# Sparse-attention and feed-forward block: score products shared at the start, PSUM-fed products and a VectorE norm at the end

## The edit

In the first pair, GpSimd makes the score products of sequence 0's last chunk (two offsets) and of sequence 1's middle chunk (four offsets). For that TensorE computes the queries a second time into `ff_ps`, ScalarE copies them with the bias to SBUF (`keep_queries`, into `attT`), and sequence 1's queries go to `at_ps[0]`, so that they need not wait for sequence 0's. In the last pair the moved value products read PSUM as `value_direct` does. For the last pair, the final norm and residual move from ScalarE and GpSimd to VectorE; GpSimd keeps the root.

```diff
         def value_direct(par, s, n):
-            w = WINDOWS.index((n, OFFS[n] // NJ))
-            return nc.vector.tensor_tensor(
-                pv[s][:, n, :, :].rearrange("p j (h d) -> p j h d", d=DH),
+            for js, blocks, jt, w in value_pieces(n):
+                done = nc.vector.tensor_tensor(
+                    pv[s][:, n, js:js + blocks, :].rearrange("p j (h d) -> p j h d", d=DH),
...
-        def value_single(eng, par, s, n):
+        def value_single(par, s, n):
...
@@ sync, last stores
-                sp.wait_ge(out_ready, nth((last, 1), s))
+                sp.wait_ge(out_last, s + 1)
@@ gpsimd, begin
+                first_score_products(0, 2)
+                first_score_products(1, 1)
                 coef1(second)
...
+            def first_score_products(s, chunk):
+                pool.wait_ge(q_kept, s + 1)
+                pool.wait_ge(k_ready, nth(first, s))
+                for n in QK_CHUNKS[chunk]:
+                    a = OFFS[n] // NJ
+                    last = nc.gpsimd.tensor_tensor(qk[s][:, n, :, a:P], attT[s][:, :, a:P], k_sb[s][:, :, 0:P - a], ALU.mult)
+                last.then_inc(qk_pool, 1)
+            def last_scale4(s):
+                pool.wait_ge(mv_ready["ln4"], nth(eighth, s))
+                scale("ln4", nth(eighth, s), slice(s, s + 1), mv["ln4"][:, s:s + 1, :, 1], eps4_col).then_inc(coef_ready["ln4"], 1)
@@ gpsimd, end
-                coef4(eighth, 0)
-                coef4(eighth, 1)
-                residual2(eighth, 0)
-                residual2(eighth, 1)
+                last_scale4(0)
+                last_scale4(1)
@@ vector, begin
                 score_products(first, 0, 1)
-                score_products(first, 0, 2)
-                score_products(first, 0, 0)
+                score_products(first, 0, 0, steps=2)
                 statistics_x(second, 0)
-                score_products(first, 1, 1)
                 score_products(first, 1, 2)
-                score_products(first, 1, 0)
+                score_products(first, 1, 0, steps=2)
                 statistics_x(second, 1)
@@ vector, last pair
             def value_products_moved(s, n):
-                dve.wait_ge(probT_ready, nth(eighth, s))
-                value_single(nc.vector, 1, s, PV_POOL[n]).then_inc(pv_dve[s], 1)
+                dve.wait_ge(probT_ready, nth(eighth, 1))
+                value_direct(1, s, PV_POOL[n]).then_inc(pv_dve[s], 1)
+            def last_subtract_mean(s):
+                dve.wait_ge(mv_ready["ln4"], nth(eighth, s))
+                dve.wait_ge(out_ready, nth(seventh, s))
+                for j in range(NJ):
+                    last = nc.vector.tensor_scalar(un[s][:, j, :], u[s][:, j, :], mv["ln4"][:, s, j, 0:1], None, ALU.subtract)
+                last.then_inc(un_last, 1)
+            def last_residual2(s):
+                dve.wait_ge(un_last, s + 1)
+                dve.wait_ge(coef_ready["ln4"], nth(eighth, s))
+                dve.wait_ge(out_free[1], 16 * (PAIRS // 2))
+                for j in range(NJ):
+                    last = nc.vector.scalar_tensor_tensor(o_sb[1][:, s, j, :], un[s][:, j, :], rstd["ln4"][:, s, j:j + 1],
+                                                          x1[1][s][:, j, :], ALU.mult, ALU.add)
+                last.then_inc(out_last, 1)
@@ vector, end
                 statistics_u(eighth, 0)
+                last_subtract_mean(0)
+                last_residual2(0)
                 gate(eighth, 1)
                 statistics_u(eighth, 1)
+                last_subtract_mean(1)
+                last_residual2(1)
@@ scalar
+            def keep_queries(s):
+                act.wait_ge(q_copied, s + 1)
+                nc.scalar.activation(attT[s][:, :, :], ff_ps[:, :, :], ACT.Identity, bias=b_col[:, 0:1]).then_inc(q_kept, 1)
...
                 keys(first, 0)
+                keep_queries(0)
                 transposed_x(first, 1)
                 keep_x(first)
                 keys(first, 1)
+                keep_queries(1)
                 values(first, 0)
...
-                normalize_ffn(eighth, 0)
-                normalize_ffn(eighth, 1)
@@ tensor, begin
+            def copy_queries(s):
+                if s:
+                    pe.wait_ge(q_kept, 1)
+                nc.tensor.matmul(ff_ps[:, :, :], w_qkv[:, 0:C], xnT[s][:, :, :], start=True, stop=True).then_inc(q_copied, 1)
             def transpose_ffn_weights():
                 pe.wait_ge(wffn_loaded, 48)
+                pe.wait_ge(q_kept, 2)
...
                 transpose_x(first, 1)
+                copy_queries(0)
                 keep_clock(free, 2)
                 keys(first, 1)
+                queries(first, 1)
+                copy_queries(1)
                 transpose_ffn_weights()
                 pe.wait_ge(pool_const, 6)
                 scores(first, 0, 1, 1)
                 pe.wait_ge(k_ready, nth(first, 1))
                 values(first, 0)
-                keep_clock(free, 8)
-                pe.wait_ge(qk_ready[0], count(first, len(QK_CHUNKS), len(QK_CHUNKS)))
-                queries(first, 1)
+                keep_clock(free, 2)
                 scores(first, 0, 0, 3)
-                keep_clock(free, 7)
-                scores(first, 1, 1, 1)
+                scores(first, 0, 2, 0)
                 pe.wait_ge(v_ready, nth(first, 0))
                 values(first, 1)
-                scores(first, 0, 2, 2)
-                scores(first, 1, 2, 2)
-                keep_clock(free, 3)
-                scores(first, 1, 0, 3, final=True)
+                scores(first, 1, 2, 1)
+                keep_clock(free, 8)
+                scores(first, 1, 0, 3)
+                scores(first, 1, 1, 0, final=True)
                 keep_clock(free, 27)
...
-                keep_clock(free, 12)
+                keep_clock(free, 13)
                 transpose_x1(eighth, 0)
```

More of the change, by code:

```diff
@@ L120, in attention_ffn_block @@
         LN = ("ln1", "ln2", "ln3", "ln4")
+        moving = ("ln1", "ln2", "ln4")
         stat = {n: sb(f"{n}_stat", [P, 2, NJ, 6]) for n in ("ln1", "ln4")}
@@ L148, in attention_ffn_block @@
         ident_step = sem("ident_step")
+        un_last, out_last = sem("un_last"), sem("out_last")
+        q_copied, q_kept, qk_pool = sem("q_copied"), sem("q_kept"), sem("qk_pool")
         veps_ready = {n: sem(f"{n}_veps_ready") for n in LN}
@@ L221, in value_direct @@
         def value_direct(par, s, n):
-            w = WINDOWS.index((n, OFFS[n] // NJ))
-            return nc.vector.tensor_tensor(
-                pv[s][:, n, :, :].rearrange("p j (h d) -> p j h d", d=DH),
-                sc_ps[:, w, :].rearrange("p (j s h) -> p j s h", s=2, h=H)[:, :, s, :].unsqueeze(3)
-                .broadcast_to([P, NJ, H, DH]),
-                v_sb[par][s][:, :].rearrange("p (j h d) -> p j h d", h=H, d=DH), ALU.mult)
-        def value_single(eng, par, s, n):
-            for js, blocks, jt, w in value_pieces(n):
-                last = eng.tensor_tensor(
+            for js, blocks, jt, w in value_pieces(n):
+                done = nc.vector.tensor_tensor(
+                    pv[s][:, n, js:js + blocks, :].rearrange("p j (h d) -> p j h d", d=DH),
+                    sc_ps[:, w, :].rearrange("p (j s h) -> p j s h", s=2, h=H)[:, jt:jt + blocks, s, :].unsqueeze(3)
+                    .broadcast_to([P, blocks, H, DH]),
+                    v_sb[par][s][:, js * C:(js + blocks) * C].rearrange("p (j h d) -> p j h d", h=H, d=DH), ALU.mult)
+            return done
+        def value_single(par, s, n):
+            for js, blocks, jt, w in value_pieces(n):
+                last = nc.gpsimd.tensor_tensor(
                     pv[s][:, n, js:js + blocks, :].rearrange("p j (h d) -> p (j h) d", d=DH),
@@ L404, in value_products @@
                 pool.wait_ge(probT_ready, nth(pair, s))
-                value_single(nc.gpsimd, par, s, PV_POOL[n]).then_inc(pv_pool[s], 1)
+                value_single(par, s, PV_POOL[n]).then_inc(pv_pool[s], 1)
             def residual2(pair, s):
@@ L553, in statistics_x, with score_products @@
                 stats("ln1", pair, s, lambda j: x_sb[par][:, s, j, :])
-            def score_products(pair, s, chunk):
+            def score_products(pair, s, chunk, steps=1):
                 dve.wait_ge(q_done, nth(pair, s))
                 dve.wait_ge(k_ready, nth(pair, s))
+                source = at_ps[0] if pair is first and s else q_ps
                 for n in QK_CHUNKS[chunk]:
@@ L568, in score_products @@
                         last = nc.vector.scalar_tensor_tensor(
-                            qk[s][:, n, jt, pt], q_ps[:, jt, pt], b_col[:, 0:1], k_sb[s][:, js, ps],
+                            qk[s][:, n, jt, pt], source[:, jt, pt], b_col[:, 0:1], k_sb[s][:, js, ps],
                             ALU.add, ALU.mult)
-                last.then_inc(qk_ready[s], 1)
+                last.then_inc(qk_ready[s], steps)
             def subtract_max(pair, h):
@@ L698, in prepare_ffn_weights @@
```

(15 more changed lines are left out.)

## The program it belongs to

```python
x = x + layernorm(attention(layernorm(x)) @ W_proj + b_proj)
# attention: softmax over s in {t, t-1, t-2, ..., t-256} of q[t].k[s]/sqrt(8), times v[s]
n = layernorm(x); prev = shift_by_one_token(n)
r = sigmoid((mu_r*n + (1-mu_r)*prev) @ W_r.T)
k = relu((mu_k*n + (1-mu_k)*prev) @ W_k.T) ** 2
x = x + layernorm(r * (k @ W_v.T))
```

## Where the time went without the edit

| | before |
|---|---|
| time, median of 3 runs | 322.27 us (322.26 to 324.1) |
| profiled execution: its time, its span | 324.12 us, 322.3 us |
| busy: PE, DVE, ACT, POOL | 92%, 83%, 67%, 69% |
| granted TensorE clock, mean of the span | 0.987 |
| granted clock in the slices from 282 to 290 us and from 314 to 322 us | 0.7, 0.6 |
| last pair, 28 later transposes on TensorE from 291.67 us on | 3.22 us |
| chain that ended last: PE, ACT, DVE, POOL | 56%, 19%, 14%, 4% |

### One profiled run, no edit

How to read it: one execution, slowest core, us unless ns; L and a number is a source line. 1 busy time by engine, 2 the same in 40 slices (tenths; PEclk the granted TensorE clock), 3 DMA queues, 4 the chain that set the end, 5 groups by cost and what they waited for, 6 DMA issues and landing times.

```text
span 322.3 us, 6704 instructions
## 1 busy us (share of the span) xinstructions
PE 296.7 (92%) x2265; PEld 233.3 (72%) x2265; DVE 268.4 (83%) x709; ACT 215.4 (67%) x607; POOL 222.5 (69%) x329
## 2 busy tenths in 40 slices
PE   7899999999999999899999999999989998969870
PEld 7467885688758885778668875888577866969760
DVE  5899999979997999799997999799979898792240
ACT  1322635886788587868787678858786879218882
POOL 6103695499858996699659975899669965645535
PEclk9999999999999999999999999999999999979996
DMA  6210012000310030101210031001010101000011
GB/s 175 87 67 0 3 66 67 1 2 0 132 65 2 2 111 21 65 0 65 65 65 0 0 130 65 0 0 65 3 63 0 65 0 67 0 0 2 1 68 66
DMA packets 7219, 13.35 MB, mean 41 GB/s; under 512 B 1312, under 2 KB 2080, under 8 KB 7200
## 3 DMA queue, kind: packets, MB, share of 16 engines
q1 hardware_dynamic: 5216, 8.85, 7.8%
q10 hardware_dynamic: 1984, 4.26, 3.6%
HBM read 4.72 MB, written 4.19 MB: 28 GB/s over the span
## 4 chain that ended last, share of the span: by engine, by line
PE 56%; ACT 19%; DVE 14%; POOL 4%; issue 3%; DVEq 2%; DMA 1%; POOLq 0%; ACTq 0%
PE at_ps L946 19%; PE sc_ps L930 10%; DVE pv L224 7%; ACT xn L784 4%; PE xk_ps L912 4%; ACT xn L703 4%; PE q_ps L917 4%; PE at_ps L971 4%; PE at_ps L977 3%; ACT prob L737 3%; PE xk_ps L922 3%; PE ff_ps L998 2%; DVEq L540 2%; DVE pv L233 2%; ACT kact L763 2%
## 5 line engine op out<-in xcount | busy, mean ns | idle before, releaser
L568 DVE SCALAR_TENSOR_TENSOR qk<-q_ps,b_col,k_sb 128x384 f32<-128x384 f32 (+5 forms) x192 | 102.9, 610 | 4.4 <-PE q_ps L917 4.1
L233 POOL TENSOR_TENSOR pv<-probT,v_sb 128x512 f32<-128x512 f32 (+3 forms) x118 | 99.1, 875 | 7.5 <-ACT probT L741 7.5
L946 PEld LDWEIGHTS at_ps<-ident,pv 128*128 128x128 f32 x640 | 73.2, 143 | 16.7 <-issue 8.5
L946 PE MATMUL at_ps<-ident,pv 128*128 128x128 f32 x640 | 79.6, 277 | 3.2 <-DVE pv L224 2.7
L376 POOL TENSOR_TENSOR ln_rstd<-ln_var,minus_half 128x4 f32<-128x4 f32 x16 | 16.2, 1015 | 37.2 <-ACT xn L784 37.2
L224 DVE TENSOR_TENSOR pv<-sc_ps,v_sb 128x512 f32<-128x512 f32 x64 | 39.1, 682 | 0.7 <-PE sc_ps L939 0.7
L930 PE MATMUL sc_ps<-qk,head_sum 128*32 128x512 f32 (+1 forms) x384 | 38.3, 526 | 0.1
L768 ACT ACTIVATE attT<-at_ps,b_col 128x512 f32<-128x512 f32 x16 | 11.0, 689 | 29.8 <-PE at_ps L946 29.5
L616 DVE SCALAR_TENSOR_TENSOR u<-th,ff_ps 128x512 f32<-128x512 f32 x16 | 11.0, 686 | 22.5 <-ACT th L757 15.6
L983 PE MATMUL xk_ps<-wr_cur,xe 128*128 128x128 f32 x128 | 25.4, 280 | 3.8 <-ACT v_sb L732 3.8
L321 POOL TENSOR_TENSOR ln_rstd<-ln_veps,minus_half 128x4 f32<-128x4 f32 (+1 forms) x23 | 27.6, 1199 | 1.8
(11 more groups left out here) (102 smaller groups left out, 588.9 us busy)
## 6 DMA issues: line engine op xcount, KB each, us to landing
x_sb<-in_L_attn_x SPq DMA_DIRECT2D x16, 256.0 KB, 2.8
x_res<-x_sb ACTq DMA_DIRECT2D x8, 512.0 KB, 2.9
out<-o_sb SPq DMA_DIRECT2D x7, 512.0 KB, 2.8
out<-o_sb SPq DMA_DIRECT2D x2, 256.0 KB, 2.0
w_qkv<-in_L_attn_W_qkv SPq DMA_DIRECT2D x1, 192.0 KB, 3.9
w_proj<-in_L_attn_W_proj SPq DMA_DIRECT2D x1, 64.0 KB, 5.5
bp_all<-in_L_attn_b_proj ACTq DMA_DIRECT2D x1, 64.0 KB, 5.6
w_ffn<-in_L_ffn_W_r SPq DMA_DIRECT2D x1, 64.0 KB, 4.4
```

Of the source, the lines that this page charges most:

```text
L233: last = eng.tensor_tensor(pv[s][:, n, js:js + blocks, :].rearrange("p j (h d) -> p (j h) d", d=DH), probT[s][:, w, jt * H:(jt + blocks) * ...
L568: last = nc.vector.scalar_tensor_tensor(qk[s][:, n, jt, pt], q_ps[:, jt, pt], b_col[:, 0:1], k_sb[s][:, js, ps], ALU.add, ALU.mult)
L946: done = nc.tensor.matmul(at_ps[s][:, jt, :], pv[s][:, m, js, :], ident2[:, P - a:2 * P - a], start=opens and jt == 0, stop=closes and jt ...
```

## Measured

Faster: a run takes 1.5% less time than it did.

| | before | after |
|---|---|---|
| time, median of 4 runs each | 323.19 us (322.26 to 325.26) | 318.51 us (318.46 to 318.54) |
| ratio after / before, 95% interval | | 0.9849 [0.9804, 0.9894] |
| profiled execution: time, span | 324.12, 322.3 us | 318.46, 316.7 us |
| granted TensorE clock, mean of the span | 0.987 | 0.993 |
| busy: PE, DVE, ACT, POOL | 92%, 83%, 67%, 69% | 93%, 84%, 67%, 71% |

The time of the kernel before goes with its mean granted clock: of 18 runs taken beside the experiments, eight took 322.31 to 322.65 us at 0.992 or 0.993, nine 323.84 to 324.12 us at 0.986 to 0.988 (the profiled execution, 324.12 us at 0.987, is like these), and one 325.40 us at 0.978. The four runs of the changed kernel lie within 0.08 us.

The account below looks back on a forecast made before the run. Each place had its own bound: VectorE's moved products holding up TensorE, the ScalarE-GpSimd chain at the end, TensorE's queue in the first pair. 322.27 - 4.1 - 1.8 + 1.1 = 317.5 us, range 315.6 to 319.8.

Parts of the forecast that it names:

- the three places: Last pair's weighted values, 4.1 us gained; end of the kernel, 1.8 us gained; first pair, 1.1 us lost.
- the largest term: Last pair: moved products reading PSUM remove TensorE's wait and most of the slow 1.7 us, 4.1 us together.
- The moved products were slow because of GpSimd: Last pair: VectorE's three products from SBUF beside GpSimd take 5.80 us; reading PSUM, about 2 us.
- The size of that term, 4.1 us: Last pair: TensorE's 2.68 us wait and most of 1.7 us of slow transposes go.
- The clock as a second cost behind the wait: Last pair: TensorE's 24 transposes after the wait take 4.51 us at a lowered clock, against about 2.8.
- the forecast's 0.7: Last pair: granted clock given for TensorE's 24 transposes behind the wait, which take 4.51 us.
- The end, 1.8 us: Last norm and residual: one fused VectorE pass saves 2.2 us, 0.4 given back at the last gate.
- The first pair, a loss of 1.1 us: First pair: TensorE's queue waits until 18.5 us, then 10 us in a row; softmax near 28.5, not 27.46 us.
- The way to a slower kernel: First pair: GpSimd's score products slow VectorE's, softmax some 5.5 us later, about 324 us; slower by over 1%: 0.03.

## Looking back

### Why the prediction came out 1 us low

Forecast were 317.5 us, within 315.6 to 319.8 us, and a gain of 1.5% with a chance of 0.84 for more than 1%; measured were 318.51 us and a ratio of 0.9849 [0.9804, 0.9894]. The direction holds, and so do the mechanisms of the three places, but the largest term was mis-sized. That the ratio came out as forecast is luck in part: the forecast started from a kernel before of 322.27 us, and the median beside the result was 323.19 us. From 322.3 us the gain is 3.8 us, 1.2%. The main cause of the gain is that VectorE's moved products no longer meet GpSimd's in SBUF: with that one step undone the kernel takes 321.70 us while TensorE's clock is kept up by unused matmuls, 3.2 us more, and 323.26 us in the median without them.

- **The moved products were slow because of GpSimd: held.** VectorE's first three took 5.80 us from SBUF beside GpSimd's products. With these left out, GpSimd only filling tiles with zeros, the same instructions took 2.02 us, TensorE did not wait, and the kernel took 318.55 us in its one run. The Trainium skill, "SBUF — State Buffer", section "Who interferes with whom", says that a VectorE instruction with two SBUF inputs contends with a GpSimd instruction that reads SBUF, and that one with at most one SBUF input, outside VectorE's two-port modes, does not. The traces agree: a 512-wide product from PSUM and SBUF took 0.68 us beside GpSimd's products and 0.68 us when GpSimd was done, and all fifteen instructions, narrower ones among them, took 7.46 us.
- **The size of that term, 4.1 us, is the step that failed.** It added TensorE's wait (2.68 us) to the larger part of 1.7 us lost to a slow clock behind it, and took both from a base of 322.27 us. But the profile came from an execution of 324.12 us, and the base from executions with a higher clock: in 18 runs of the kernel before, those at 322.31 to 322.65 us had a mean clock of 0.992 or 0.993, those near 324 us 0.986 to 0.988. No execution near 322.3 us was profiled. That the clock held behind the wait in them is worked out from these means, and from the changed kernel with the products back in SBUF: its two fastest runs, 321.66 and 321.71 us, took what it took with the clock kept up, 321.70 us. So from a base of 322.3 us the clock had nothing to give back. On the other side the wait was sized too small: the products cost 3.2 us and not 2.7. With the slow products and the clock kept up the 52 transposes run from 281.18 to 290.16 us, 8.98 us, where they take 5.85 us in an unbroken row, 3.13 us more. Of that 2.69 us lie between the first 28 and the last 24; another 0.22 us lie in the first 28, which took 3.44 us against 3.22 us for 28 unbroken, and the rest lies where the row starts anew behind the wait. The two errors cancelled in part, by luck. With what the runs measured, 322.3 - 3.2 - 1.8 + 1.1 = 318.4 us.
- **The clock as a second cost behind the wait: held, but only for some executions.** With the moved products back in SBUF, ten runs went from 321.66 to 324.58 us, at mean clocks from 0.995 down to 0.981. In the slowest of these the 24 transposes behind the 2.69 us wait took 5.38 us with a granted clock of 0.50, which is the 1.2 GHz level, and TensorE had been idle ahead of them. In the profiled execution before, the granted clock over the 4.51 us of these transposes was 0.62; the forecast's 0.7 is the mean of a whole 8 us slice. Nine pairs of unused matmuls in the wait brought the granted clock to 1.00, the same transposes to 2.85 us, and all nine runs to 321.56 to 321.85 us. The Trainium skill, "TensorE: Matmul & The Clock Gate", section "What's actually happening", has the clock at one of two levels, set by how busy TensorE has been, and the number of slow matmuls at a kernel's start varying between runs of one kernel; these rows agree with the two levels, and show such a variation in the middle of a kernel.
- **The end, 1.8 us: held.** With the norm and residual back on ScalarE and GpSimd the kernel takes 320.27 us, 1.76 us more. The stretch from the last gate to the last sum fell from 6.86 to 4.69 us, 2.2 us, and 0.4 us went back because the first sequence's residual holds up that gate on VectorE. That residual came late because its root did: GpSimd first made the sum of the pair before, from 305.77 to 307.04 us, and ended the root at 308.30 us, though the variance was there at 305.38 us. No run changed that order.
- **The first pair, a loss of 1.1 us: held.** With the first pair alone put back the kernel takes 317.41 us, 1.10 us less. TensorE's queue waits until 18.41 us for the copied queries and is then busy for 9.99 of 10.00 us; VectorE, freed of six products, stands idle for 4.70 us in front of the softmax, which starts at 28.44 instead of 27.46 us. About 2 us of that queue, from 24.47 to 26.45 us, are eight pairs of unused matmuls that keep the clock up, ahead of two score groups whose products were all made at 22.9 us. No run left them out, so it stays open how much of the loss belongs to the sharing itself.
- **The way to a slower kernel, that GpSimd's score products slow VectorE's: did not happen.** VectorE's eight score products took 3.86 us beside GpSimd's, and 3.88 us with the same shapes in the last pair before, where GpSimd does little. Here one of VectorE's tensors lies in PSUM.

### What to carry to other kernels

Before costs from a profile are taken from a measured time, compare the profiled execution's own time with the runs: a cost that only some executions show, here the clock behind a wait of TensorE, cannot be taken from the time of the others. When VectorE and GpSimd work side by side on element-wise products, give VectorE an operand in PSUM if there is one: here, with TensorE waiting for the products, that was worth 3.2 us. Work taken from an engine that is not last, at the price of a longer queue on the one that is, came out as a loss here, and its size could be read by adding up that queue: 1.1 us forecast, 1.10 us measured. Such a sum should also be searched for entries that need not stand there, as the eight pairs of unused matmuls in it.

### What the runs showed of the hardware that was not expected

- A VectorE instruction with a single tensor operand can also be held up by GpSimd. The first mean subtraction at the end (four instructions, SBUF to SBUF, f32) took 1.90 us beside GpSimd's 1.27 us sum, the second 0.91 us; of the eight instructions one took 1.31 us, the one that started 0.04 us after that sum, and the median 0.278 us. It cost nothing, since the pass behind it waited for the root. The Trainium skill, "SBUF — State Buffer", section "Who interferes with whom", names `tensor_scalar` among the operations that can take the port shared with GpSimd; this row agrees.
- A TensorE wait of 2.69 us was followed by a granted clock of 0.50 in the one execution of that kernel that was profiled (324.58 us, the moved products in SBUF). Ten runs of it lay 2.9 us apart, and the two fastest took the time of the kernel with the clock kept up, so the clock seems to have held in these; none of them was profiled.
- The penalty fell unequally on the two engines. Side by side from SBUF, VectorE's five instructions went from 2.02 to 5.80 us, while GpSimd's six products went from 6.26 us (VectorE reading PSUM) to 7.24 us.
